# Loading token-major context first and reordering the opening of a two-layer cross-attention kernel

## What was changed

The three token tiles and the constants (`cols`) are issued ahead of `ctxT`, and `wk0_first` ahead of the mask, `xT` and the queries' weights. PE does 24 warm-up matmuls, then the transposes, layer 1's keys and values, key chunk 0, and all the queries. ACT evacuates the transposes before layer 1's keys, and DVE splits `aT` before it evacuates layer 1's values. The instructions are the same but for ten more warm-up matmuls.

```diff
-WARM_UP = 14
+WARM_UP = 24
...
             for name, dst, src in (
+                    *((f"ctx{t}", ctx_tok[:, t, :], ctx_d[:, t, :]) for t in range(KT)), ("cols", cols[:, :], cols_d),
                     ("ctxT", ctxT[:, :, :], ctxT_d), ("wk1", wk1[:, :, :], wk1_d), ("wv1", wv1[:, :, :], wv1_d),
-                    *((f"ctx{t}", ctx_tok[:, t, :], ctx_d[:, t, :]) for t in range(KT)), 
-                    ("cols", cols[:, :], cols_d), ("mask0", mask_u8[0:TQ, :], mask0_d), ("xT", xT[:, :, :], xT_d),
+                    ("wk0_first", wk0[:, 0, :, :], wk0_d[:, 0, :, :]),
+                    ("mask0", mask_u8[0:TQ, :], mask0_d), ("xT", xT[:, :, :], xT_d),
                     ("wq0_first", wq0[:, half[0], :], wq0_d[:, half[0], :]),
-                    ("wk0_first", wk0[:, 0, :, :], wk0_d[:, 0, :, :]),
                     ("wq0_rest", wq0[:, half[1], :], wq0_d[:, half[1], :]),
...
# PE
+            pe.wait_ge(loaded["cols"], 16)
+            for c in range(NC):
+                for t in range(KT):
+                    if c == 0:
+                        pe.wait_ge(normed, t + 1)
+                    ins = nc.tensor.transpose(CTX_BANKS[c][:, t * KP:(t + 1) * KP], ctx_tok[0:KP, t, c * P:(c + 1) * P],
+                                              ident[0:KP, 0:KP])
+                ins.then_inc(ctx_turned, 1)
             pe.wait_ge(loaded["ctxT"], 16)
             pe.wait_ge(loaded["wk1"], 16)
...
-            pe.wait_ge(loaded["cols"], 16)
-            ...                                    # the same transposes
+            pe.wait_ge(loaded["wk0_first"], 16)
+            keys0(0)
             pe.wait_ge(loaded["xT"], 16)
             pe.wait_ge(loaded["wq0_first"], 16)
             queries0((0, 1))
-            pe.wait_ge(loaded["wk0_first"], 16)
-            keys0(0)
             pe.wait_ge(loaded["wq0_rest"], 16)
             queries0((2, 3)).then_inc(q0_done, 1)
...
# ACT
-            act.wait_ge(k1_done, 1)
-            copy(k1[:, :], FILL_B[:, 0:KN], scale=-DH1 ** -0.5, bias=nbk1[:, :]).then_inc(k1_ready, 1)
             for c in range(NC):
                 act.wait_ge(ctx_turned, c + 1)
                 copy(aT[:, c, 0:KPAD], CTX_BANKS[c][:, 0:KPAD], scale=col("gamma0", c), bias=col("beta0", c)) \
                     .then_inc(aT_ready, 1)
+            act.wait_ge(k1_done, 1)
+            copy(k1[:, :], FILL_B[:, 0:KN], scale=-DH1 ** -0.5, bias=nbk1[:, :]).then_inc(k1_ready, 1)
...
# DVE: the loop that writes aT_hi and aT_lo moves ahead of the six additions that write v1
```

More of the change, by code:

```diff
@@ L770, in _ @@
                                         ALU.subtract, ALU.mult).then_inc(normed, 1)
+            for c in range(NC):
+                dve.wait_ge(aT_ready, c + 1)
+                nc.vector.tensor_copy(aT_hi[:, c, 0:KPAD], aT[:, c, 0:KPAD]).then_inc(aT_hi_ready, 1)
+                dve.wait_ge(aT_hi_ready, c + 1)
+                minus(nc.vector, aT_lo[:, c, 0:KPAD], aT[:, c, 0:KPAD], aT_hi[:, c, 0:KPAD]).then_inc(aT_lo_ready, 1)
             dve.wait_ge(loaded["cols"], 16)
@@ L781, in _ @@
             ins.then_inc(v1_ready, 1)
[L782 to L786, removed]
             keys0(0)
```

## The computation

```python
# layer 0: 16 heads of 32; layer 1: 32 query heads on 8 key heads of 16
a = layer_norm(ctx) * gamma + beta
Q, K, V = x @ Wq.T, a @ Wk.T, a @ Wv.T
x1 = x + tanh(gate) * (softmax(Q K^T / sqrt(32) + mask) V) @ Wo.T
q, k, v = x1 @ Wq1 + bq, ctx @ Wk1 + bk, ctx @ Wv1 + bv      # context not normed here
x2 = (softmax(q k^T / 4 + mask1) v) @ Wo1 + bo + x1
out = layer_norm(x2) * gamma1 + beta1
```

## Baseline

| | |
|---|---|
| profiled execution | 103.29 us |
| span of its slowest core, core 2 | 101.5 us |
| spans of the 8 cores | 100.1, 99.6, 101.5, 99.0, 98.2, 99.7, 99.8, 97.8 us |
| mean granted TensorE clock, cores 2 and 7 | 0.965, 0.985 |
| PE busy, core 2 | 89.9 us (89%) |
| first statistics of the context (DVE L762) begin, on the landing of a `ctx_tok` tile | 9.49 us |
| `ctxT`, first transfer issued (at 0.74 us), 728 KB, to landing | 4.8 us |
| first load of `wq`, issued at 5.45 us, end of the wait | 15.90 us |
| last ten of the twelve context transposes (PE L417) | 1.25 us |
| key chunks 0 and 1 of layer 0 (PE L346, x16 in all) | 6.9 us |
| first scores of layer 0 (PE L437) begin | 25.94 us |
| chain that ended last | PE 60%, DMA 16%, issue 10% |

### One profiled run, no edit

How to read it: one execution, slowest core, us unless ns; L and a number is a source line. 1 busy time by engine, 2 the same in 40 slices (tenths; PEclk the granted TensorE clock), 3 DMA queues, 4 the chain that set the end, 5 groups by cost and what they waited for, 6 DMA issues and landing times.

```text
span 101.5 us, 2025 instructions; the slowest of 8 cores (97.8 to 101.5 us)
## 1 busy us (share of the span) xinstructions
PE 89.9 (89%) x686; PEld 69.5 (68%) x686; DVE 57.1 (56%) x190; ACT 49.3 (49%) x146; POOL 18.2 (18%) x36
## 2 busy tenths in 40 slices
PE   3989958999899999999999997998999999998700
PEld 3976848858469786877889894866678686566200
DVE  0002998402493842848531359899798889573170
ACT  5000317000986654777711047699878888562000
POOL 7500480000084931013000300001001001100020
PEclk9999996559999999999999999999999999999999
DMA  2999899998820030599674000461000000000002
GB/s 71 324 179 298 200 271 429 394 270 273 286 97 3 0 146 0 97 163 341 245 100 121 0 0 0 161 136 21 0 0 0 0 6 3 3 0 6 0 0 81
DMA packets 4308, 12.00 MB, mean 118 GB/s; under 512 B 610, under 2 KB 2102, under 8 KB 3866
## 3 DMA queue, kind: packets, MB, share of 16 engines
q1 hardware_dynamic: 4298, 11.87, 40.8%
HBM read 10.34 MB, written 0.99 MB: 112 GB/s over the span
## 4 chain that ended last, share of the span: by engine, by line
PE 60%; DMA 16%; issue 10%; SPq 5%; DVE 3%; POOLq 1%; POOL 0%; ACT 0%; DVEq 0%
PE bank L330 13%; PE bank L385 11%; DMA wq<-in_wq 10%; PE bank L346 7%; PE bank L337 5%; SPq L272 4%; PE bank L551 4%; DMA q_stack<-q_park 4%; PE bank L529 4%; PE bank L468 3%; PE bank L579 3%; PE bank L437 3%; PE bank L451 2%; DMA q_park<-q_lo 2%; PE bank L597 2%
## 5 line engine op out<-in xcount | busy, mean ns | idle before, releaser
L640 ACT ACTIVATE probs<-bank,nmax 100x361 f32<-100x361 f32 x48 | 26.7, 562 | 5.7 <-DVE nmax L732 5.2
L732 DVE CUSTOM_DVE_ANT_0 bank<-bank,mask 100x361 f32<-100x361 f32 x48 | 25.0, 549 | 5.5 <-PE bank L551 3.7
L385 PEld LDWEIGHTS bank<-cols,probs 100*121 100x121 f32 x144 | 19.9, 185 | 4.6 <-issue 2.7
L385 PE MATMUL bank<-cols,probs 100*121 100x100 f32 x144 | 22.0, 271 | 0.3
L248 DVE COPY probsT<-bank 121x300 f32<-121x300 f32 x27 | 12.5, 466 | 6.1 <-PE bank L385 6.1
L551 PE MATMUL bank<-k_stack,q_stack 96*100 96x362 f32 x28 | 11.7, 419 | 0.3 <-DMA q_stack<-q_park 0.3
L630 ACT ACTIVATE probsT<-bank 121x300 f32<-121x300 f32 x21 | 8.8, 420 | 2.0 <-PE bank L385 1.6
L640 ACT ACTIVATION_READ_ACCUMULATOR probs<-bank,nmax 100x1 f32 x48 | 9.6, 199 | 0.0
L762 DVE BATCH_NORM_STATS2 stats<-ctx_tok 121x6 f32<-121x512 f32 x3 | 2.1, 687 | 9.5 <-DMA ctx_tok<-in_ctx 9.5
L231 POOL TENSOR_TENSOR wv_lo<-wv,wv_hi 128x1024 fp32r<-128x1024 f32 x2 | 4.7, 2367 | 14.4 <-ACT wv_hi L630 14.4
L579 PE MATMUL bank<-probsT,v 121*32 121x200 f32 (+1 forms) x102 | 7.2, 333 | 0.0
(11 more groups left out here) (96 smaller groups left out, 136.0 us busy)
## 6 DMA issues: line engine op xcount, KB each, us to landing
wo<-in_wo SPq DMA_DIRECT2D x2, 1024.0 KB, 13.7
wq<-in_wq SPq DMA_DIRECT2D x2, 512.0 KB, 10.6
wv<-in_wv SPq DMA_DIRECT2D x2, 512.0 KB, 14.1
wq<-in_wq SPq DMA_DIRECT2D x1, 1024.0 KB, 19.1
ctx_tok<-in_ctx SPq DMA_DIRECT2D x3, 256.0 KB, 7.3
wk<-in_wk SPq DMA_DIRECT2D x1, 768.0 KB, 12.0
ctxT<-in_ctxT SPq DMA_DIRECT2D x1, 728.0 KB, 4.8
k_stack<-k_park SPq DMA_DIRECT2D x3, 181.0 KB, 5.1
```

Source lines behind the costliest of these rows:

```text
L385: ins = nc.tensor.transpose(turn_bank(n)[0:KP, t * TQ:(t + 1) * TQ], probs[0:TQ, i % NPROBS, t * KP:(t + 1) * KP], ident[0:TQ, 0:TQ])
L640: nc.scalar.activation(probs[0:TQ, u % NPROBS, 0:TK], bank[0:TQ, 0:TK], ACT.Exp, bias=nmax[0:TQ, u:u + 1], scale=-1.0, accum_out=den[0:TQ, ...
L732: nc.vector.tensor_tensor_reduce(out=bank[0:TQ, 0:TK], in0=bank[0:TQ, 0:TK], in1=mask[0:TQ, :], scale=scale, scalar=F32_MAX, op0=ALU.add, ...
```

## Expected

It took PE's waiting and halved clock in the opening as the bound: core 2's queries end at 22.3 us instead of 25.5, 3.2 less; slowest span about 99 us, time 1.8 above: 100.8 us, range 99.2 to 103.2.

## On the chip

Slower: a run takes 13.7% more time than it did.

The changed kernel takes 117.69 us (median of 4 executions, 117.16 to 118.22), the kernel before beside it 104.63. The ratio is 1.1365 (95% interval 1.1289 to 1.1442): slower by 13.7%.

A forecast was written before the change was run, and what follows sets the result against it.

The forecast's parts named there:

- the token tiles land by 6 us and the transposes run at about 9: Opening: token tiles, now the first 768 KB, land between 3.5 and 6 us; norming takes 4.9 us, so transposes follow.
- the ten warm-up matmuls end near 9 us and that the chain of work then ends at 22.3 us: Opening on core 2: the warm-up's last ten matmuls add 2.2 us; PE work through the queries ends at 22.3, not 25.5.
- sixteen query matmuls: Opening on core 2: sixteen took 3.71 us at the lowered clock, the next sixteen 1.92; the forecast counted queries as 2 x 1.92.
- the 1.25 us put down for the transposes: Opening: the transposes' term in PE's chain of work, ahead of layer 1's keys at 2.67 us.
- without a gap: Opening: PE runs from transposes through queries unbroken, since the queries' weights land near 17 us and are wanted at 18.5.
- the other cores gain less: Cores other than core 2 gain less than its 3.2 us: most kept their clock, and core 7 is already at 97.8.
- the rest follows it, being one chain of PE work: After the opening: everything later on core 2 moves earlier by the 3.2 us gained there.
- The strongest rival: Opening: tiles land late, PE idles after warm-up, clock falls; keys and values 1 cost 5.4 us more; about 105.5 (slower: 0.07).

## Afterwards

### Why the prediction was wrong

The prediction said 100.8 us; 117.69 was measured. The main cause of the loss is a lower granted TensorE clock after the opening, in two falls. One, to 0.81 from about 16 us to the end, makes a core about 10 us longer: two cores that had it alone went from 99.0 and 99.8 us to 108.9 and 110.0. The other, to 0.5 for about ten microseconds at the start of layer 1, makes a core 4 to 7 us longer. Only the second was shown to come with the change; the larger part of the measured loss is the first, which the kernel before has too, in other executions.

**That the token tiles land by 6 us and the transposes run at about 9:** right, near enough. On core 2 the first statistics began at 4.37 us, the transposes at 9.48.

**That the ten warm-up matmuls end near 9 us and that the chain of work then ends at 22.3 us:** near enough where the clock held, though by terms that missed. The "sixteen query matmuls" are eight, each counted twice, which changes no time. The warm-up ended at 9.65 us on core 2; the 1.25 us put down for the transposes was the time of ten of the twelve, which took 1.41; and "without a gap" failed, as layer 1's keys started at 11.0 to 12.7 us instead of 10.3, with a wait of 1.84 us for their weights on core 2: these and `ctxT` now come behind the tiles. On fourteen cores that kept the clock, in two later traces, the queries ended at 22.2 to 23.2 us. On core 2 of the first measurement they ended at 25.4.

**That "the other cores gain less":** right, and it left little to gain. In the trace before, the queries of the seven other cores ended at 21.7 to 23.6 us already; the 25.5 was core 2's alone. With neither fall, the median core spans 98.8 us with the change and 98.8 before, on the same chip. With the long warm-up written in as many instructions as the short one (14 matmuls of 220 columns instead of 24 of 128), the two executions in which every core kept a mean clock of 0.98 took 101.39 and 101.67 us, inside the stated range of 99.2 to 103.2. The lowest execution of the kernel before, in all sets, was 102.81.

**That "the rest follows it, being one chain of PE work":** this step failed. It took the speed of the rest for given, and it counted the ten warm-up matmuls as 2.2 us at the start and as nothing later on. From the first scores to the end core 2 took 89.6 us (25.84 to 115.4) instead of 75.6 (25.94 to 101.5), with the same work. The strongest rival had looked for a lost clock only in the opening, as the price of a pause there, and put it at 105.5 us.

*The fall to 0.81.* With layer 1's keys and values computed on zeros, in the same order, it came on none of 16 pairs of cores, on a chip where the same order with real data and the short warm-up had it on 8 of 20 and the kernel before on 13 of 28. So on that chip it hangs on the data of these 5.3 us of matmuls, which both kernels have. With the real data, but the two parted by 2.7 us of matmuls on zeros, it came on none of 28, against 6 of 28 in the changed kernel beside it: that points to their being run together, but isn't proof. Nor do they explain every such fall: with the warm-up of 14 matmuls of 220 columns one pair fell only at 63 to 64 us. That the change brings the fall wasn't shown, and two of three comparisons speak against it: in the first the changed kernel had it in 4 of 4 executions and the kernel before took 103 to 105 us in three of 4; in the two later ones, each on a chip of its own, the changed kernel had it on 6 of 60 pairs, the kernel before on 39 of 88, and the medians were 110.17 against 111.28 and 108.86 against 111.17 us. Why the first comparison came out the other way is open. The Trainium skill ("TensorE: Matmul & The Clock Gate", Part 1: The HAM clock gate) tells of a peak-current limiter at 13/16 of the clock; the recorded 0.81 agrees.

*The fall to 0.5.* This one is the change's own, and what brings it is not the order of the work but the ten extra warm-up matmuls. They shift a transfer of 0.02 MB on an instruction queue, so that on most cores it begins within 1.6 us of the issue of the write that parks layer 1's queries in memory, where it had begun 3.7 us or more after it. That write then takes 3.4 to 4.6 us instead of 2.1 to 2.3, PE runs dry for 1.3 to 2.6 us, and its clock falls. With 14 warm-up matmuls of 220 columns instead of 24 of 128, the same time on zeros, the write took 2.1 to 2.3 us on all eight cores of the trace and no core paused; with ten more (narrower) warm-up matmuls set ahead of the old code, six of eight cores had the long write and spanned 108 to 110 us where the other two spanned 102. With the old order and 24 matmuls of 128 columns six of eight cores had the long write, and with the new order and 14 none had. Over ten traces the fall to 0.5 followed on 33 of the 34 cores with the long write. On the other one PE paused for 1.50 us, the clock stayed at 1.00, and the core spanned 99.7 us, which speaks for the lower clock, and not the wait, as what costs most. Not every such fall has this cause: two cores, in two traces, fell to 0.5 without the long write. The Trainium skill ("Runtime: NRT & Kernel Launch", Instruction fetch mechanics) says that each sequencer fetches its code in blocks of 16 KiB over a DMA queue of its own while it runs, mostly hidden. The 0.02 MB agree. It was hidden on the 46 cores where it began 1.8 us or more after the issue of the write, and not on the 34 where it began earlier. Where the clock kept 1.0 until then, the fall cost 7 us a core (105.8 us instead of 98.8, medians of one set), and the changed kernel took 108.14 us or more in all 19 of its executions.

### What to carry to other kernels

A gain in the opening is only worth what the rest of the kernel keeps: read the granted clock of every core over the whole span before the terms of a stretch are summed, and compare kernels beside each other on more than one chip where the clock falls at random. Adding instructions can move a later code transfer, as ten matmuls did here; where a short transfer to memory and back stands on the critical path, look at what the instruction queue moves beside it, and try a longer warm-up by wider matmuls before one by more of them.

### What the runs showed of the hardware that was not expected

The clock fell to 0.81 on pairs of cores: 0 and 1, 2 and 3, 4 and 5, 6 and 7, always both of a pair, while the other pair of the die often kept 1.0. In the traces it did not come back to 1.0 before the end of the span, and after a pause of 2 us and ten microseconds at 0.5 it came back to 0.81. Whether it falls differs from execution to execution, and perhaps from chip to chip.

Where one packet of 0.02 MB on the instruction queue began within 1.6 us of the issue of a 200 KB write, that write landed 1.1 to 2.5 us later than elsewhere, though most of it had moved at over 350 GB/s: only a remnant, at 6 to 26 GB/s, was late.

The granted clock that the views print isn't a measurement in the first microseconds. A trace's first clock record begins at 4.4 to 7.7 us, and at 13.7 to 16.9 us in the kernel with 24 warm-up matmuls of 75 columns; before it the views print 1.00 for want of a record. On core 0 of that kernel layer 1's keys, begun at 11.84 us, took 4.21 us instead of 2.67 while the view shows 1.00, and the first record begins at 15.0 us. Half the clock up to there and the full clock behind it would give about that time (an estimate from the 2.67 us).
